# Spreading the next batch's attention over the current batch's feed-forward layer, one core of a Trainium2

## The chip, the core and the metric

The kernel runs on one core of one Trainium2 chip. The metric is device time in microseconds (us), from the first to the last instruction of the core; three runs were taken of the kernel before, and one more execution was profiled.

## The reference

Four batches of 512 tokens with 512 features go through a gated cross-attention and a gated feed-forward layer:

```python
x = x + jnp.tanh(g_xattn[0]) * _L0_xattn_ref(_layernorm(x, axis=-1), ctx_1024, ...)
x = x + jnp.tanh(g_ffn[0]) * _L0_ffn_ref(_layernorm(x, axis=-1), ...)
# _L0_xattn_ref: 16 heads of 32, layer norm of each head of q and k
q = _ln((x @ Wq + bq).reshape(b, s1, H, HD), qn_w, qn_b)
ctx = _attn(qT, k, v)                # softmax over 496 context rows
ctx = ctx + _attn(qT, k_dca, v_dca)  # and one over the last 16 rows
return ctx @ Wo + bo
# _L0_ffn_ref: weights are 4-bit codes with a scale for each 32 values
gate = jnp.einsum('th,nh->tn', xt, Wg)      # MLP_DIM = 4096
up = jnp.einsum('th,nh->tn', xt, Wu)
gelu = jnp.tanh(0.79788 * (gate + 0.044715 * gate ** 3)) * gate * 0.5 + gate * 0.5
out = jnp.einsum('tn,hn->th', gelu * up, Wd)
```

Within a batch the feed-forward layer needs the attention's result. The attention of the next batch needs nothing of the current batch.

## The kernel before

At the start all engines turn the 4-bit weights into pairs of f16 values (a high and a low part) and store them in HBM (`wscratch`). After that the work goes batch by batch, and the order on each engine is the order in which the code is written; semaphores couple the engines. The parts of a batch are:

- **Preparation**: `prepare(b, c)`, cut into 32 pieces: y and x are turned on TensorE, keys, values and queries are projected in f32, the heads are normalized on VectorE, and keys and queries are split into high and low f16 parts and turned.
- **Heads**: for each of 16 heads, four products of a 128-row tile of queries with all keys go to `ringA`, VectorE takes maxima of them (`tile_maxima`, L1222); four products with the maxima subtracted go to `ringB`, ScalarE takes exp of each twice (f32 at L612, f16 at L613), and the low part, the difference of the two, is made by GpSimd for two tiles (L450) and by VectorE for the other two (L1245); `weigh` (L821, L825) multiplies by the values into `ringO`, and VectorE sums and divides (L1252 to L1263).
- **Tail**: the context is turned (L858), projected with Wo (L870), added to x, normalized, split and turned (L894) into `xT`.
- **Feed-forward layer**: 32 chunks of 128 hidden features. A chunk has 24 matmuls for gate and up (L908, three f16 products for each of four k) into `ringB`, a Gelu on ScalarE (L655), a product with up on VectorE (L1345), a high part on ScalarE (L659) and a low part on GpSimd (L457), and then 12 matmuls of the down projection (L918), one chunk late. These accumulate over all 32 chunks in `ringO` and `ringT`, four banks of PSUM, and the output is added to x once, at the end (L1359).

The preparation of batch b + 1 already runs in the chunks of batch b, a piece after each `gate_up`. Heads and tail have the core for themselves, since they need the banks in which the feed-forward layer accumulates. Every load of a chunk's weights waits until the chunk that used the buffer is done (`weights`, two buffers each).

## Time and profile before

| | us |
|---|---|
| median of three runs (lowest, highest) | 2039.45 (2038.66, 2040.79) |
| span of the profiled execution | 2039.8 |
| TensorE busy | 1719.4 |
| VectorE busy | 966.6 |
| ScalarE busy | 843.5 |
| GpSimd busy | 326.9 |

The profiled execution has no time of its own beside its span; the span lies 0.35 above the median and inside the three runs. Busy time of TensorE is a union of modelled spans and says little on how fast it worked. The span divides into a start up to 277.66, four stretches of heads and tail (the first from 277.66 to 433.07, its work paired with no other), three stretches of feed-forward layer with preparation, and a last feed-forward layer alone from 1783.88 to the end.

### The profile page before, as it was taken

What the parts mean: (1) busy time and instruction counts of PE and PEld (TensorE: products, weight loads), DVE (VectorE), ACT (ScalarE), POOL (GpSimd) and SP (SyncE); (2) the same over time, 40 slices, a digit from 0 to 9 for tenths busy, and PEclk for the clock granted to TensorE, in tenths of its full rate; (3) what the DMA queues carried; (4) which work ended last, traced back from release to release, by engine and by line L of the source; (5) the groups of instructions that cost most, each with busy time, mean ns of one, the idle gap of its engine ahead of it and who ended that gap; (6) DMA issues with size and microseconds to landing.
All of it is one profiled execution on the core that took longest, in us unless ns stands there. A gap on an engine that the chain in (4) does not pass through costs nothing.

```text
span 2039.8 us, 30597 instructions
## 1 busy us (share of the span) xinstructions
PE 1719.4 (84%) x9560; PEld 879.0 (43%) x9560; DVE 966.6 (47%) x1899; ACT 843.5 (41%) x1296; POOL 326.9 (16%) x290
## 2 busy tenths in 40 slices
PE   1543667789999977889999977799999977799998
PEld 1321334544444434534444434444444445444443
DVE  4999868743452057633451068632541178610101
ACT  3996277622123247522223257431223277422222
POOL 1000013211111123211111123111111123111111
PEclk8555967789999977889999977889999967899999
DMA  7784100012223320022222220022233210023332
GB/s 240 261 271 152 42 1 0 1 47 80 75 93 93 94 89 0 1 62 78 78 92 95 83 84 0 1 78 78 67 104 93 72 68 0 1 88 100 100 108 87
DMA packets 82399, 161.08 MB, mean 79 GB/s; under 512 B 13728, under 2 KB 32672, under 8 KB 82304
## 3 DMA queue, kind: packets, MB, share of 16 engines
q1 hardware_dynamic: 82304, 159.84, 24.5%
q8 instruction: 56, 0.92, 0.2%
q14 instruction: 39, 0.32, 0.0%
HBM read 130.45 MB, written 29.36 MB: 78 GB/s over the span
## 4 chain that ended last, share of the span: by engine, by line
issue 68%; PE 19%; POOL 8%; ACT 2%; DVE 1%; POOLq 1%; DVEq 0%; ACTq 0%; PEldq 0%
PE ringB L908 9%; POOL phl L450 4%; POOL ihl L457 3%; PE ringO L918 2%; PE ringT L918 2%; PE ringO L821 2%; ACT phl L613 1%; PE ringA L755 1%; PE ringA L769 1%; PE ringA L780 1%; ACT pf L612 1%; PE ringB L810 0%; PE ringO L825 0%; DVE pmx L1222 0%; POOL rstd L440 0%
## 5 line engine op out<-in xcount | busy, mean ns | idle before, releaser
L908 PE MATMUL ringB<-xT,wgu 128*128 128x512 f16 x3072 | 693.0, 383 | 3.5 <-ACT xT L640 3.5
L908 PEld LDWEIGHTS ringB<-xT,wgu 128*128 128x128 f16 x3072 | 302.5, 99 | 372.3 <-issue 15.8
L1345 DVE SCALAR_TENSOR_TENSOR it<-ringB,mu,gl 128x512 f32<-128x512 f32 x128 | 96.1, 751 | 764.5 <-PE ringB L908 763.7
L457 POOL TENSOR_TENSOR ihl<-it,ihl 128x512 f16<-128x512 f32 x128 | 159.5, 1246 | 972.9 <-ACT ihl L659 972.9
L655 ACT ACTIVATE gl<-ringB,dg 128x512 f32<-128x512 f32 x128 | 88.0, 687 | 369.5 <-PE ringB L908 369.3
L612 ACT ACTIVATE pf<-ringB,exp_scale 128x512 f32<-128x512 f32 x256 | 179.4, 701 | 122.6 <-PE ringB L810 122.6
L450 POOL TENSOR_TENSOR phl<-pf,phl 128x512 f16<-128x512 f32 x128 | 147.7, 1154 | 439.5 <-ACT phl L613 439.2
L659 ACT ACTIVATE ihl<-it 128x512 f16<-128x512 f32 x128 | 80.6, 630 | 332.4 <-DVE it L1345 332.4
L1222 DVE TENSOR_REDUCE pmx<-ringA 128x32 f32<-128x512 f32 x256 | 164.0, 684 | 74.7 <-PE ringA L780 73.2
L918 PE MATMUL ringO<-wdn,ihl 128*128 128x512 f16 x768 | 186.6, 379 | 0.3 <-POOL ihl L457 0.3
L918 PE MATMUL ringT<-wdn,ihl 128*128 128x512 f16 x768 | 186.6, 379 | 0.0
L613 ACT ACTIVATE phl<-ringB,exp_scale 128x512 f16<-128x512 f32 x256 | 180.5, 705 | 0.0
L821 PE MATMUL ringO<-vv,phl 128*128 (+1 forms) x2048 | 177.4, 254 | 2.7 <-POOL phl L450 1.8
L810 PE MATMUL ringB<-qkT 98*128 (+1 forms) x256 | 103.9, 450 | 85.9 <-ACT phl L613 81.5
L821 PEld LDWEIGHTS ringO<-vv,phl 128*128 128x128 f16 x2048 | 155.0, 126 | 31.8 <-issue 27.0
L780 PE MATMUL ringA<-qkT 96*128 (+1 forms) x256 | 103.2, 481 | 27.7 <-DVE pmx L1222 10.5
L918 PEld LDWEIGHTS ringT<-wdn,ihl 128*128 128x128 f16 x768 | 75.1, 98 | 90.6
L918 PEld LDWEIGHTS ringO<-wdn,ihl 128*128 128x128 f16 x768 | 73.2, 98 | 91.7 <-issue 21.3
L1245 DVE TENSOR_TENSOR phl<-pf,phl 128x1024 f16<-128x1024 f32 x64 | 78.3, 1224 | 47.9 <-ACT phl L613 47.0
L696 PE MATMUL ringO<-identb,phl 128*128 128x128 bf16 x192 | 28.5, 302 | 77.4 <-ACT phl L485 77.4
L810 PEld LDWEIGHTS ringB<-qkT 98*128 (+1 forms) x256 | 24.7, 105 | 141.6 <-issue 105.6
L825 PE MATMUL ringO<-vd,phl 128*128 (+1 forms) x512 | 81.6, 252 | 0.0
(195 smaller groups left out, 1782.3 us busy)
## 6 DMA issues: line engine op xcount, KB each, us to landing
wgu<-wscratch SPq DMA_DIRECT2D x128, 512.0 KB, 4.0
wdn<-wscratch SPq DMA_DIRECT2D x128, 256.0 KB, 2.7
wscratch<-xnT SPq DMA_DIRECT2D x32, 512.0 KB, 2.9
wscratch<-xnT SPq DMA_DIRECT2D x32, 256.0 KB, 2.2
phl<-L_ffn_gate_W_packed_dram SPq DMA_DIRECT2D x32, 128.0 KB, 2.7
phl<-n_L_ffn_up_W_packed_dram SPq DMA_DIRECT2D x32, 128.0 KB, 2.8
xn<-in_x_dram SPq DMA_DIRECT2D x4, 1024.0 KB, 5.2
x_sb<-in_x_dram SPq DMA_DIRECT2D x4, 1024.0 KB, 5.4
```

Of the source, the lines that this page charges most:

```text
L450: i = pool.tensor_tensor(phl[:, n, 1, k, :], pf[:, k, :], phl[:, n, 0, k, :], ALU.subtract)
L457: pool.tensor_tensor(ihl[:, n, 1, :], it[:, n, :], ihl[:, n, 0, :], ALU.subtract).then_inc(s_il, 1)
L612: act.activation(pf[:, k, :], ringB[:, k % R, :], ACT.Exp, scale=exp_scale[:, 0:1])
L613: act.activation(phl[:, n, 0, k, :], ringB[:, k % R, :], ACT.Exp, scale=exp_scale[:, 0:1]).then_inc(sb_free, 1)
L655: act.activation(gl[:, n, :], ringB[:, 0, :], ACT.Gelu_apprx_tanh, scale=dg[:, bass.ds(c, 1)]).then_inc(g_free, 1)
L780: pe.matmul(ringA[:, tt % R, :], qT[0:QW, bass.ds(h, 1), tt * P:(tt + 1) * P].rearrange("p a t -> p (a t)"), kT[0:QW, bass.ds(h, 1), :].re ...
L810: pe.matmul(ringB[:, k % R, :], kT[0:KW, bass.ds(h, 1), k * P:(k + 1) * P].rearrange("p a t -> p (a t)"), qT[0:KW, bass.ds(h, 1), :].rearr ...
L821: pe.matmul(ringO[:, 0, tt * VW:(tt + 1) * VW], phl[:, n, l, k, tt * P:(tt + 1) * P], vv[:, k, bass.ds(h, 1), :].rearrange("p a w -> p (a ...
L908: i = pe.matmul(ringB[:, m, :], w[:, wl, m, k, :], xT[:, xl, k, :], start=(k == 0 and e == 0), stop=(k == KT - 1 and e == 2))
L918: i = pe.matmul(acc(tt), ihl[:, n, il, tt * P:(tt + 1) * P], w[:, wl, :], start=(first and e == 0), stop=(stop and e == 2))
L1222: dve.tensor_reduce(pmx[:, tt, :], ringA[:, tt % R, :].rearrange("p (g k) -> p g k", k=DCA), AX.X, ALU.max).then_inc(sa_free, 1)
L1345: dve.scalar_tensor_tensor(it[:, n, :], ringB[:, 1, :], mu[:, bass.ds(c, 1)], gl[:, n, :], ALU.mult, ALU.mult).then_inc(s_it, 1)
```

## The change

The whole attention of batch b + 1 (preparation, heads, tail) is cut into 192 steps (`attention(a, p)`), and the feed-forward layer of batch b into 192 half units (`feed_forward(u)`); each engine's program alternates between the two, written out in full. Banks 0 to 3 of PSUM belong to the feed-forward layer and 4 to 7 to the attention (`MB` maxima, `SB` scores, `OB` and `OB + 1` outputs and projections), with a pair of semaphores (`full`, `free`) for each bank. The first batch's attention has no partner, and its maxima and scores use banks 1 and 0 as second banks.

```diff
+NB = 4
+NBLK = NC // NB
+HB = 6 * NB
+NHU = HB * NBLK
+PACE = 7
+P_Y, P_X = 0, 9
+P_KV, P_Q = 2, 18
+P_TK, P_TQ = 28, 38
+P_HEAD = 48
+P_C, P_J1, P_J0 = 155, 158, 162
+P_C3 = 169
+P_J, P_J2, P_J3 = 171, 172, 173
+P_L = 184
+MB, SB, OB = 4, 5, 6
+def head_step(p):
+    return divmod(p - P_HEAD, PACE)
...
+            for p in range(NHU):
+                attention(0, p)
+            for u in range(B * NHU):
+                feed_forward(u)
+                if u < (B - 1) * NHU:
+                    attention(u // NHU + 1, u % NHU)
```

A head starts every 7 steps. On TensorE (n, o = head_step(p)):

```diff
+                if o == 1 and 0 <= n < H:
+                    turn_max(n)
+                h, k = (n, o // 2 - 1) if o else (n - 1, TT - 1)
+                if o % 2 == 0 and 0 <= h < H:
+                    scores(h, k)
+                if o in (0, 1, 3, 5) and 0 <= n + 1 < H:
+                    scores_max(n + 1, (0, 1, 3, 5).index(o))
+                if o >= 3 and 0 <= n - 1 < H:
+                    weigh(n - 1, o - 3)
```

On VectorE the maxima follow their product in the same step, and a head's sums and division are made in two halves:

```diff
+                if o in (0, 1, 3, 5) and 0 <= n + 1 < H:
+                    tile_maxima(n + 1, (0, 1, 3, 5).index(o))
+                    if o == 5:
+                        negated_maxima(n + 1)
+                if o in (4, 6) and 0 <= n - 1 < H:
+                    head_out(n - 1, o // 2 - 2)
```

Four chunks make a block of 24 half units: 16 of gate and up (6 matmuls each), 8 of down (6 each). The down projection accumulates over one block only, in the same banks 0 to 3, and VectorE adds it to x after each block. ScalarE takes no Gelu; it is made of a Square, a Tanh and three passes of VectorE:

```diff
+                    if part == 0:
+                        dve.wait_ge(s_sq3, g + 1)
+                        dve.scalar_tensor_tensor(it[:, g % FR, :], it[:, g % FR, :], 1.0, ps[:, bank, :],
+                                                 ALU.add, ALU.mult).then_inc(s_u, 1)
+                    if part == 1:
+                        dve.wait_ge(s_t, g + 1)
+                        dve.scalar_tensor_tensor(it[:, g % FR, :], it[:, g % FR, :], 1.0, ps[:, bank, :],
+                                                 ALU.add, ALU.mult).then_inc(free[bank], 1)
+                    if part == 2:
+                        dve.drain()
+                        dve.wait_ge(full[bank + 1], ffn_unit(b, c // NB, bank + 1, n) + 1)
+                        dve.scalar_tensor_tensor(it[:, g % FR, :], it[:, g % FR, :], INNER, ps[:, bank + 1, :],
+                                                 ALU.mult, ALU.mult).then_inc(free[bank + 1], 1)
...
+                if 0 <= b < B and r >= HB - TT:
+                    tt = r - (HB - TT)
+                    dve.wait_ge(full[tt], ffn_unit(b, i, tt, 2) + 1)
+                    t = dve.scalar_tensor_tensor(x_sb[:, b % R, tt, :], ps[:, tt, :], out_scale[:, 0:1],
+                                                 x_sb[:, b % R, tt, :], ALU.mult, ALU.add)
```

Moved to GpSimd are the low parts of all four tiles of a head (L450 has two), the splitting of the values (`split_values`, from VectorE) and the adding of the output bias to x. The two value products of the last key tile become one matmul of 194 columns. The down weights of four chunks come in one load of 1 MB, where each chunk had a load of 256 KB; the gate and up weights of a chunk are loaded as soon as its up product is done.

TensorE in the middle of a head, before: products of a head with keys (`ringB`, L810, and `ringA`, L780), maxima turned (L803), and no feed-forward work.

```order
L779 REGISTER_ALU
L780 MATMUL ringA<-qkT 128x512
L779 REGISTER_ALU
L780 MATMUL ringA<-qkT 128x512
L809 REGISTER_ALU
L810 MATMUL ringB<-qkT 128x512
L809 REGISTER_ALU
L810 MATMUL ringB<-qkT 128x512
L800 REGISTER_ALU
L801 REGISTER_ALU
L803 MATMUL ringT<-ident16,mneg 2x128 x4
```

TensorE after, in the same part of the program (L998 is gate and up, L880 and L863 the products of a head, L902 the values, `ps` all of PSUM):

```order
L998 MATMUL ps<-xT,wgu 128x512 x6
L871 MATMUL ps<-ident16,mneg 2x128 x4
L863 MATMUL ps<-qkT 128x512
L998 MATMUL ps<-xT,wgu 128x512 x6
L880 MATMUL ps<-qkT 128x512
L998 MATMUL ps<-xT,wgu 128x512 x6
L863 MATMUL ps<-qkT 128x512
L902 MATMUL ps<-vv,phl 128x194
L902 MATMUL ps<-vv,phl 128x97 x6
L902 MATMUL ps<-vv,phl 128x194
```

Six matmuls of the feed-forward layer now stand ahead of each step of a head.

VectorE before, one head: four maxima (`pmx`), the negated maxima, sums, division, and the low part of two tiles (L1245).

```order
L1222 TENSOR_REDUCE pmx<-ringA 128x32
L1227 ISA
L1228 TENSOR_REDUCE mneg<-pmx 128x4
L1229 TENSOR_SCALAR mneg<-pmx 128x4
L1249 ISA
L1252 TENSOR_REDUCE osum<-ringO 128x128 x2
L1254 RECIPROCAL orec<-ringO 128x8
L1257 TENSOR_TENSOR odiv<-osum,orec 128x256
L1263 ISA
L1263 TENSOR_TENSOR xn<-odiv 128x4x32
L1244 REGISTER_ALU
L1245 TENSOR_TENSOR phl<-pf,phl 128x1024
```

VectorE after, in the same part (`it` is the feed-forward layer's, L1358, L1362 and L1367 its three passes):

```order
L1358 SCALAR_TENSOR_TENSOR it<-it,ps 128x512
L1247 TENSOR_REDUCE pmx<-ps 128x32
L1362 SCALAR_TENSOR_TENSOR it<-it,ps 128x512
L1247 TENSOR_REDUCE pmx<-ps 128x32
L1367 SCALAR_TENSOR_TENSOR it<-it,ps 128x512
L1247 TENSOR_REDUCE pmx<-ps 128x32
L1262 TENSOR_REDUCE osum<-ps 128x128
L1263 RECIPROCAL orec<-ps 128x4
L1265 TENSOR_TENSOR odiv<-osum,orec 128x128
L1269 TENSOR_TENSOR xn<-odiv 128x2x32
L1247 TENSOR_REDUCE pmx<-ps 128x32
L1255 TENSOR_REDUCE mneg<-pmx 128x4
```

The low part has gone, sums and division come in halves, and a pass of the feed-forward layer stands ahead of most of the maxima.

## Rows read from the trace of the kernel before

**Rows 1.** Windows by stage; counts of instructions in brackets.

```profile
core 0: us, PE busy (x) PEld busy (x) DVE busy (x) ACT busy (x) POOL busy (x), PEclk, DMA share, GB/s
277.66:433.07 155.41, 118.71 (x912) 70.71 (x913) 111.92 (x218) 95.29 (x162) 38.73 (x34) 0.75 0.01 1
433.07:728.25 295.18, 293.13 (x1380) 137.43 (x1380) 92.12 (x159) 75.09 (x107) 41.86 (x33) 0.99 0.27 84
728.25:883.61 155.36, 115.83 (x909) 70.14 (x909) 110.68 (x216) 94.04 (x161) 38.73 (x34) 0.76 0.08 28
...
1629.36:1783.88 154.52, 115.40 (x909) 70.75 (x909) 111.12 (x216) 95.14 (x161) 38.73 (x34) 0.77 0.07 24
1783.88:2039.80 255.92, 250.31 (x1152) 112.87 (x1152) 26.75 (x36) 62.68 (x80) 36.92 (x32) 0.99 0.30 96
```

**Rows 2.** Timeline of PE: start us, us, what, idle before; feed-forward layer 0 begins.

```profile
433.07 7.95 PE L908 MATMUL ringB<-xT,wgu 128*128 128x512 f16 x24 [0.93 <-ACT xT L640]
```

**Rows 3.** Timeline of PE near the end of that stretch.

```profile
722.03 0.60 PE L780 MATMUL ringA<-qkT 96*128 96x512 f16 x2 [2.05 <-ACT qkT L562]
```

**Rows 4.** Timeline of PE, one chunk of the last feed-forward layer.

```profile
1813.72 5.34 PE L908 MATMUL ringB<-xT,wgu 128*128 128x512 f16 x24
1818.90 1.46 PE L918 MATMUL ringO<-wdn,ihl 128*128 128x512 f16 x6
...
1821.49 5.34 PE L908 MATMUL ringB<-xT,wgu 128*128 128x512 f16 x24
```

**Rows 5.** Timeline of PE, values of the first batch's last head.

```profile
409.40 0.52 PE L821 MATMUL ringO<-vv,phl 128*128 128x97 bf16 x8
...
409.84 0.52 PE L821 MATMUL ringO<-vv,phl 128*128 128x97 bf16 x8
```

**Rows 6.** Groups of PE, 433.07 to 883.61: count, busy us, mean ns, idle before.

```profile
L803 PE MATMUL ringT<-ident,mneg 128*2 128x128 f16 x64 | 7.8, 259 | 3.2 <-DVE mneg L1229 3.2
L870 PE MATMUL ringA<-wo,xnT 128*128 128x512 f32 x16 | 7.4, 597 | 0.0
...
L894 PE MATMUL ringT<-ident,ihl 128*128 128x128 f16 x32 | 4.2, 309 | 6.7 <-DVE ihl L1332 6.4 <-ACT xT L640 0.3
...
L858 PE MATMUL ringT<-ident,xn 128*128 128x128 f32 x16 | 2.5, 293 | 0.0
```

**Rows 7.** Groups of ScalarE, 433.07 to 883.61.

```profile
L612 ACT ACTIVATE pf<-ringB,exp_scale 128x512 f32<-128x512 f32 x64 | 44.9, 701 | 30.9 <-PE ringB L810 30.9
```

**Rows 8.** Groups of ScalarE, whole span.

```profile
L655 ACT ACT_TABLE_LOAD x19 | 24.4, 1283 | 60.2 <-PE ringB L908 60.2
```

**Rows 9.** Groups of VectorE, 433.07 to 883.61.

```profile
L1222 DVE TENSOR_REDUCE pmx<-ringA 128x32 f32<-128x512 f32 x64 | 41.0, 684 | 18.4 <-PE ringA L780 18.0 <-issue 0.3
L1345 DVE SCALAR_TENSOR_TENSOR it<-ringB,mu,gl 128x512 f32<-128x512 f32 x32 | 24.0, 751 | 180.3 <-PE ringB L908 180.0 <-issue 0.3
L1245 DVE TENSOR_TENSOR phl<-pf,phl 128x1024 f16<-128x1024 f32 x16 | 19.6, 1224 | 11.5 <-ACT phl L613 11.3
L1252 DVE TENSOR_REDUCE osum<-ringO 128x128 f32<-128x384 f32 x32 | 16.2, 545 | 4.4 <-PE ringO L825 4.4
```

**Rows 10.** Groups of VectorE, 204 to 277.66, where GpSimd has one short instruction.

```profile
L1176 DVE TENSOR_TENSOR phl<-phl,kwb 128x512 f32<-128x512 f32 x4 | 2.8, 692 | 0.3
```

**Rows 11.** Timeline of all engines, GpSimd and VectorE side by side.

```profile
548.67 1.64 POOL L457 TENSOR_TENSOR ihl<-it,ihl 128x512 f16<-128x512 f32 x1 [10.05 <-ACT ihl L659]
...
549.37 1.49 DVE L1176 TENSOR_TENSOR phl<-phl,kwb 128x512 f32<-128x512 f32 x1
```

**Rows 12.** Groups of GpSimd, 433.07 to 883.61.

```profile
L450 POOL TENSOR_TENSOR phl<-pf,phl 128x512 f16<-128x512 f32 x32 | 36.9, 1154 | 93.9 <-ACT phl L613 93.8
```

**Rows 13.** The page's DMA issues; KB each, median us to landing.

```profile
wgu<-wscratch SPq DMA_DIRECT2D x128, 512.0 KB, 4.0
wdn<-wscratch SPq DMA_DIRECT2D x128, 256.0 KB, 2.7
```

**Rows 14.** Timeline of all engines at the end.

```profile
2033.08 1.46 PE L918 MATMUL ringT<-wdn,ihl 128*128 128x512 f16 x6
```

More of the change, by code:

```diff
@@ L661, in batch @@
[L661 to L672 removed]
+                                       ps16[:, bank, 0:512].rearrange("p (k t) -> p k t", k=KT),
@@ L675, in _ @@
+            for p in range(NHU):
+                attention(0, p)
+            for u in range(B * NHU + HB):
+                feed_forward(u)
+                if u < (B - 1) * NHU:
+                    attention(u // NHU + 1, u % NHU)
         @block.tensor
@@ L947, in _, with scores_max @@
-            with pe.Fori(0, B - 1) as b:
-                batch(b, False)
-            batch(B - 1, True)
+                    e.then_inc(full[bank], 1)
+                def scores_max(h, tt):
+                    if tt == 0:
+                        for which in range(2):
+                            src, unit = qk_unit(a, which, h // 2)
+                            pe.wait_ge(free[src], unit + 1)
+                    bank, unit = maxima_unit(a, h, tt)
+                    emptied(bank, unit)
+                    pe.matmul(ps[:, bank, :], qT[0:QW, h, tt * P:(tt + 1) * P], kT[0:QW, h, :],
+                              start=True, stop=True).then_inc(full[bank], 1)
@@ L1100, in _, with attention @@
             dve.drain()
-            def prepare(b, c):
+            def attention(a, p):
                 def head_roots(v):
```

1280 lines of the change are left out of this document (616 added, 664 removed).

## The prediction

> **What bounds the kernel now.** I read the windows by stage first [rows 1]. In a feed-forward stretch TensorE is busy for 293.1 of 295.2 us at a granted clock of 0.99 (its upper level, 2.4 GHz), and the other engines wait for it. In heads and tail it is busy for some 116 of 155 us, at a mean of 0.76: it goes back and forth between 2.4 and 1.2 GHz, and no engine is full (VectorE 111, ScalarE 94, GpSimd 39 us). ScalarE loses 30.9 us there waiting for a product to take the exp of [rows 7]: a chain through four engines sets this part. So the kernel alternates between a stage bound by TensorE and one bound by latency. One batch period is (1783.88 - 433.07) / 3 = 450.3 us [rows 1], three times; around it stand 433.1 us of start and first attention and 255.9 us of last feed-forward layer, together 2039.8, the span. The median is 0.35 lower.
>
> **TensorE's work in a merged batch.** A merged batch can't be shorter than its TensorE work at 2.4 GHz. A chunk takes 1821.49 - 1813.72 = 7.77 us, of which gate and up 5.18, 216 ns a matmul [rows 4]; 32 chunks are 248.6. The stretch with preparation has 295.2; less 248.6, less 2.6 for its first 24 matmuls at the lower clock (7.95 against 5.34 [rows 2, 4]), less a wait of 2.05 [rows 3], less four products of head 0 (0.9) leaves 41.0 for the preparation. Heads: 128 products of 512 columns at 0.216 are 27.6; the values take 0.44 for 10 matmuls of 97 columns, once for each of 64 tiles, 28.2 [rows 5]. The change has 6 of 97 and 2 of 194 columns, the same 970, so I keep 28.2. Turning the maxima shows 7.8 at mixed clocks, 5 taken [rows 6]. Tail: the projection 2 x 7.4 (ringB has as much as ringA), turns 2.5, and 4.2 at the low clock, so 2.1 [rows 6]: 19.4. Sum: 248.6 + 41.0 + 60.8 + 19.4 = 370 us. Against 450.3 that is 80 us less for each of three periods, 241 in all, if TensorE never waits.
>
> **Do the other engines fit in 370?** VectorE has 92.1 + 110.7 = 203 per period [rows 1]. Two more passes per chunk at 0.75 add 48; adding the output after each of 8 blocks instead of once, 28 more passes, adds 21; the low parts leave (-19.6); splitting values leaves (20 passes of at most 0.69 [rows 10], taken as -11), the bias too (-3); sums in halves repeat the fixed cost of four small operations, some +9, going by 545 ns for 384 elements [rows 9]. Sum 247. ScalarE: 75 + 94 = 169, plus 32 passes at 0.7 [rows 7], about 190. The table loads [rows 8] go: the changed program holds one. GpSimd: 42 + 39 = 81, plus 32 low parts at 1.154 (37) [rows 12], 20 operations of the split and 4 of the bias at about as much (28): 145. The trace has no GpSimd split; bounds are 14 (VectorE's own price) and 40. Nobody but TensorE is near 370.
> By ScalarE: Activation LUTs, Table sets, of the Trainium skill, Tanh and Exp share a set, a switch costs 2.66 us with its drain; the trace shows 1.283 for the load.
>
> **What waiting is left.** Each bank of the heads has one buffer now. I went through one head cycle of seven steps: TensorE 7 x 1.295 (six matmuls at 0.216) + 60.8 / 16 = 12.9 us. VectorE in it: four maxima 2.7 [rows 9], negated maxima and sums some 3.1, feed-forward passes 3.9 to 4.7, together about 10.5. Two maxima products stand in adjacent steps (o = 0 and 1). Count from the start of step o = 0. VectorE begins the second half of a head's sums at 0.2 and needs 1.3; its feed-forward pass waits for ScalarE's, which stands behind two exps of 0.7, until about 2.0 to 2.3, and takes 0.75; the maxima take 0.68: 3.5 to 3.8. TensorE wants the bank after 1.73 + 1.30 + 0.25 = 3.3. It waits 0.2 to 0.5, and with a port wait (below) about 1. All TensorE work queued behind that product waits too. I take 0.75 a head, 12 a batch; the floor is 0.
> In preparation steps 18 to 31 VectorE has eight normalizations of three passes (0.69, and one at 1.49, [rows 10, 11]), 23 us, two root chains of some 4, queries, sums and low parts 9, feed-forward 8: 48, against 14 x 1.295 + 13.7 of query projections + 3.6 of turns = 35 on TensorE. VectorE gets 12 us behind; the two pairs of feed-forward banks let it be about three to five steps late, some 5. Behind its passes wait the free banks of gate and up. With GpSimd's double split of the last tile (8 x 1.15 = 9 us) ahead of a low part that the down matmuls of step 20 need, I take 7 + 3 = 10 for the preparation. The tail has ample slack: 0. So a merged batch is 370 + 22 = 392, and three save 3 x (450.3 - 392) = 175.
>
> **The port.** The trace shows VectorE and GpSimd in each other's way: the add of L1176 takes 692 ns where GpSimd is idle and 1.49 us beside a low part, which itself takes 1.64 instead of 1.154 [rows 10, 11, 12]. After the change GpSimd is busy 145 of 392 us, 37%, and VectorE has about 140 operations of this kind (norms, small products of the division). At 37% of half of 1.154 each, that is 30 us on VectorE: 277, still below 370. Were each to wait out a whole 1.154, it would be 247 + 161 = 408, and VectorE would bound.
> SBUF — State Buffer, SBUF: two separate sides, of the Trainium skill has this as an exclusive lock: a VectorE operation with two SBUF inputs and a GpSimd operation block each other for their whole length. By that rule, the trace agrees; moving work onto GpSimd is then no free relief.
>
> **The two ends.** First attention: its banks stay double; VectorE loses 1.22 and gains 0.56 a head [rows 9], GpSimd gains two low parts, 4.6 of some 8 us. The bounds are -16 (ScalarE's 6.4 us of work a head and small gaps) and +16 (the port on each head); I take 5 less. The last feed-forward layer: before, 255.9. TensorE's 248.6, and the end after its last matmul, 2039.8 - 2034.5 = 5.3 [rows 14], shrinks by two passes to about 3.5. But 1 MB of down weights takes 2.7 + 3 x 1.3 = 6.6 us by the slope between 256 and 512 KB [rows 13]; a gate load issued 5.2 us after it shares 1.4 us with it, lands 5.4 after issue and is wanted after 5.2: 0.2 to 1 for each of 7 blocks, 4 taken. Sum 256, no change. In the merged batches each step is longer than 1.8 us, so both loads hide; without that cover they cost the same 4 each.
>
> **Sum.** 2039.8 - 175 - 5 = 1860; less 0.35 for the median it stays 1860.
>
> **Rivals.**
> (1) TensorE hardly waits: the five steps of slack absorb VectorE's lag. A batch is 370 to 380: 1795 to 1829 with the first attention as above. For it: VectorE's 247 of 370. Against: adjacent maxima products on a single bank. Chance 0.18.
> (2) My forecast, batch 380 to 405: 1829 to 1900. Chance 0.54.
> (3) VectorE and the port bind. A batch of 408 gives 2039.8 - 3 x 42.3 - 5 = 1908; up to 440, 2004. For it: the 1.49 above. Against: most VectorE work reads PSUM, and maxima keep 684 ns beside GpSimd's low parts in the heads now [rows 9]. Chance 0.22.
> (4) Slower: the single maxima bank works in lockstep. For each of 64 maxima products TensorE would find VectorE behind a feed-forward pass and a port wait, 0.75 + 1.154 = 1.9 us, 122 a batch: 370 + 122 = 492, 2039.8 + 3 x 41.7 = 2165. It decides from 80 / 64 = 1.25 us each. Against: two of four products have two steps between them, 2.6 us of feed-forward matmuls as cover. Chance 0.04.
> About 0.02 remains, in or around no change. A measurement of this kernel tells 0.2% (4 us) from nothing; faster by more than that has 0.94, within it 0.01, slower 0.05.
> The range of 1795 to 1925 holds (1), (2) and the lower third of (3), eight in ten; likeliest case alone, 1829 to 1900.
>
> **What would show it.** Three merged stretches of 380 to 405 us from the first gate matmul of one batch to that of the next, granted clock 0.99 or 1.0 all through, TensorE's idle time before L863 (behind VectorE's `pmx`) about 12 us a batch, and before L998 or L1014 in the first 40 steps some 10. VectorE busy for 250 to 280 a batch, GpSimd near 145. Last stretch 252 to 260. The prediction is wrong if the merged batch is over 405, with idle time before L998 instead of L863 (VectorE then bounds), if the clock falls in it, or if single instructions (L1247, L998) take longer than before, since I price all of them as they were.

## The result and the profile after

The changed kernel takes 1897.6 us (median of 4, 1895.6 to 1898.3), beside 2040.1 for the kernel before (2038.7 to 2042.2): ratio 0.9301, 95% interval 0.9288 to 0.9315. The profiled execution has a span of 1893.9 us. The page's sums of busy time:

```profile
PE 1633.5 (86%) x9048; PEld 830.4 (44%) x9048; DVE 1200.7 (63%) x2299; ACT 911.5 (48%) x1405; POOL 554.0 (29%) x513
...
PE 46%; DVE 24%; DVEq 6%; issue 5%; ACT 3%; POOL 3%; POOLq 2%; DMA 1%; SPq 0%; ACTq 0%
```

The second line is the chain that ended last. TensorE has 46% of it and VectorE 24%; that alone doesn't say where, so the windows by stage come next: first attention, three merged batches, last feed-forward layer (they answer to [rows 1]).

```profile
274.65:449.26 174.61, 127.87 (x787) 75.88 (x786) 122.09 (x246) 98.86 (x162) 75.96 (x66) 0.72 0.01 4
449.26:844.00 394.74, 376.56 (x2160) 189.53 (x2161) 257.48 (x474) 190.04 (x298) 136.38 (x123) 0.99 0.20 63
844.00:1242.67 398.67, 377.48 (x2162) 189.66 (x2160) 258.06 (x475) 190.04 (x298) 136.41 (x123) 0.99 0.22 71
1242.67:1641.80 399.13, 378.09 (x2162) 190.43 (x2160) 258.25 (x475) 190.16 (x298) 136.42 (x123) 0.98 0.22 69
1641.80:1893.90 252.10, 248.85 (x1153) 112.56 (x1151) 90.83 (x129) 65.19 (x96) 36.95 (x32) 1.00 0.33 105
```

The merged batches are where the time came from: 3 x 450.3 became 1192.5, 158.3 us less. The start is 3.0 shorter (the first maxima product is at 274.65 instead of 277.66), the last layer 3.8. But the first attention, in which nothing is merged, went from 155.4 to 174.6: 19.2 us were given back. The sum is -158.3 - 3.0 - 3.8 + 19.2 = -145.9, which is the difference of the spans; the medians differ by 142.5. The 3.0 of the start need no cause: experiments 1, 2, 3, 9 and 10, in which nothing ahead of that product is edited, reach it between 274.6 and 277.3. The two questions left are what those 19.2 us are, and what is left inside a merged batch.

**Inside a merged batch.** Three windows of the first one: preparation, heads, tail.

```profile
449.26:547.00 97.74, 89.58 (x378) 42.96 (x379) 63.37 (x120) 32.73 (x50) 29.30 (x30) 0.95 0.15 44
547.00:790.00 243.00, 232.99 (x1512) 120.20 (x1511) 167.84 (x306) 141.96 (x223) 98.07 (x85) 1.00 0.22 70
790.00:844.00 54.00, 53.98 (x274) 26.38 (x273) 26.27 (x50) 15.35 (x26) 9.01 (x8) 1.00 0.21 69
```

TensorE is idle for 8.2 us in the preparation, at a mean granted clock of 0.95, for 10.0 in the heads, and not at all in the tail. TensorE's groups over the whole batch say whom it waits for (count, busy us, mean ns, idle before them):

```profile
L998 PE MATMUL ps<-xT,wgu 128*128 128x512 f16 x768 | 185.4, 383 | 0.8 <-ACT xT L692 0.8
L1014 PE MATMUL ps<-wdn,ihl 128*128 128x512 f16 x384 | 93.3, 383 | 3.7 <-POOL ihl L543 3.7
...
L863 PE MATMUL ps<-qkT 96*128 96x512 f16 x64 | 24.5, 383 | 7.6 <-DVE pmx L1247 7.4
...
L852 PE MATMUL ps<-ident,cat 128*98 128x128 f16 (+1 forms) x128 | 9.6, 226 | 6.7 <-ACT qkT L654 3.6 <-DVE cat L1239 3.0
```

The maxima products (L863) wait for VectorE to empty their single bank, the down products (L1014) once for GpSimd, the turns of the queries and keys (L852) for ScalarE and VectorE.

**At the turn of a batch.** The second and third merged batch are 4 us longer than the first. VectorE's timeline of the second has a wait that the first has not; below it stands SyncE's queue at that time, and then a group of TensorE in the second batch, the projections of keys and values:

```profile
859.98 2.47 DVE L1276 BATCH_NORM_STATS2 bst<-x_sb 128x6 f32<-128x512 f32 x4 [8.10 <-DMA x_sb<-in_x_dram]
```

```profile
844.62 2.76 SPq L460 DMA_DIRECT2D out_dram<-x_sb  x4
854.55 0.39 SPq L387 DMA_DIRECT2D x_sb<-in_x_dram  x1
854.99 0.50 SPq L431 DMA_DIRECT2D wgu<-wscratch  x1
```

```profile
L826 PE MATMUL ps<-wkv,qkT 128*128 128x512 f32 x32 | 16.8, 651 | 2.4 <-DVE phl L1206 2.4
```

The statistics wait for x, whose load waits until the previous batch's results have left the same buffer, and the next gate weights are queued behind it. VectorE's program goes in order, so while it waits it doesn't empty the banks of the projections, and TensorE stands idle before them: 2.4 us in the second batch, 3.4 in the third, nothing in the first.

**In the first attention.** VectorE's groups from 290 to 400 us with one of TensorE's below them, and then two places of the timelines. L1265 is the product of the division, L1269 the addition of its two parts into `xn` (the recorded text of experiment 5 calls it a copy); both read two operands in SBUF.

```profile
L1247 DVE TENSOR_REDUCE pmx<-ps 128x32 f32<-128x512 f32 x49 | 32.4, 687 | 1.9
L1265 DVE TENSOR_TENSOR odiv<-osum,orec 128x128 f32<-128x128 f32 x25 | 21.6, 863 | 2.3
L1262 DVE TENSOR_REDUCE osum<-ps 128x128 f32<-128x384 f32 x24 | 13.3, 554 | 16.0 <-PE ps L902 16.0
L1269 DVE TENSOR_TENSOR xn<-odiv 128x64 f32<-128x64 f32 x25 | 13.0, 519 | 1.9
L1256 DVE TENSOR_SCALAR mneg<-pmx 128x4 f16<-128x4 f32 x13 | 5.2, 399 | 0.0
...
L863 PE MATMUL ps<-qkT 96*128 96x512 f16 x49 | 25.4, 518 | 12.0 <-DVE pmx L1247 12.0
```

```profile
343.40 1.15 POOL L530 TENSOR_TENSOR phl<-pf,phl 128x512 f16<-128x512 f32 x1 [1.80 <-ACT phl L674]
343.55 1.15 DVE L1265 TENSOR_TENSOR odiv<-osum,orec 128x128 f32<-128x128 f32 x1
...
426.30 0.29 DVE L1265 TENSOR_TENSOR odiv<-osum,orec 128x128 f32<-128x128 f32 x1
426.67 0.23 DVE L1269 TENSOR_TENSOR xn<-odiv 128x64 f32<-128x64 f32 x1
```

The same division takes 1.15 us beside a GpSimd low part and 0.29 when GpSimd is idle; it starts 0.15 us after GpSimd's and ends 0.15 after it. The mean over 25 of them is 0.863, and even the negation of 4 numbers a partition has a mean of 399 ns. The place isn't a matter of chance: all 24 divisions that begin in this window meet a low part, and 12 of them begin 0.15 us after it. Operations that read PSUM (L1247, 687 ns; L1262, 554) have the times that they have in experiment 4 without the low parts (686, 554).

### The profile page after: what moved, and what is told of

Read it like the earlier page. It is cut to its first block, busy times and chain, and to the rows that moved or that the text cites. A ratio compares the mean times of both kernels' runs of the same rounds, so it can differ in the third digit from the quotient of the medians.

```text
span 1893.9 us, 25905 instructions
## 1 busy us (share of the span) xinstructions
PE 1633.5 (86%) x9048; PEld 830.4 (44%) x9048; DVE 1200.7 (63%) x2299; ACT 911.5 (48%) x1405; POOL 554.0 (29%) x513
## 3 DMA queue, kind: packets, MB, share of 16 engines
q8 instruction: 70, 1.15, 0.2%
## 4 chain that ended last, share of the span: by engine, by line
PE 46%; DVE 24%; DVEq 6%; issue 5%; ACT 3%; POOL 3%; POOLq 2%; DMA 1%; SPq 0%; ACTq 0%
PE ps L998 20%; PE ps L1014 13%; DVE xn L1269 4%; DVE odiv L1265 4%; PE ps L902 3%; PE ps L924 3%; DVE pmx L1247 3%; DVE osum L1262 2%; PE ps L863 2%; PE ps L880 2%; DVEq L1251 1%; DVE phl L1231 1%; DVE it L1367 1%; DVEq L1264 1%; DVE phl L1233 1%
## 5 line engine op out<-in xcount | busy, mean ns | idle before, releaser
L998 PE MATMUL ps<-xT,wgu 128*128 128x512 f16 x3072 | 720.8, 381 | 1.4 <-ACT xT L692 0.8
L998 PEld LDWEIGHTS ps<-xT,wgu 128*128 128x128 f16 x3072 | 298.8, 98 | 335.6 <-issue 21.8
L530 POOL TENSOR_TENSOR phl<-pf,phl 128x512 f16<-128x512 f32 x256 | 296.3, 1158 | 493.7 <-ACT phl L674 493.4
L1014 PE MATMUL ps<-wdn,ihl 128*128 128x512 f16 x1536 | 363.5, 381 | 11.3 <-POOL ihl L543 11.3
L673 ACT ACTIVATE pf<-ps,exp_scale 128x512 f32<-128x512 f32 x256 | 175.8, 687 | 255.3 <-PE ps L880 249.6
L543 POOL TENSOR_TENSOR ihl<-it,ihl 128x512 f16<-128x512 f32 x128 | 151.3, 1182 | 431.9 <-ACT ihl L749 431.3
L1247 DVE TENSOR_REDUCE pmx<-ps 128x32 f32<-128x512 f32 x256 | 174.4, 688 | 87.7 <-PE ps L863 78.3
L1014 PEld LDWEIGHTS ps<-wdn,ihl 128*128 128x128 f16 x1536 | 148.7, 98 | 177.2 <-POOL ihl L543 12.8
L1358 DVE SCALAR_TENSOR_TENSOR it<-it,ps 128x512 f32<-128x512 f32 x128 | 87.6, 684 | 138.9 <-ACT it L738 138.1
L674 ACT ACTIVATE phl<-ps,exp_scale 128x512 f16<-128x512 f32 x256 | 174.3, 681 | 0.0
L902 PE MATMUL ps<-vv,phl 128*128 128x97 bf16 (+1 forms) x2048 | 173.8, 235 | 0.0
L902 PEld LDWEIGHTS ps<-vv,phl 128*128 128x128 f16 x2048 | 146.1, 108 | 62.5 <-issue 14.5
L1262 DVE TENSOR_REDUCE osum<-ps 128x128 f32<-128x384 f32 x128 | 71.0, 555 | 109.8 <-PE ps L902 107.8
L863 PE MATMUL ps<-qkT 96*128 96x512 f16 x256 | 106.9, 418 | 37.1 <-DVE pmx L1247 36.5
L1362 DVE SCALAR_TENSOR_TENSOR it<-it,ps 128x512 f32<-128x512 f32 x128 | 87.6, 685 | 79.2 <-ACT it L742 79.1
L880 PE MATMUL ps<-qkT 98*128 98x512 f16 x256 | 107.5, 420 | 11.6 <-ACT qkT L660 10.1
L1269 DVE TENSOR_TENSOR xn<-odiv 128x64 f32<-128x64 f32 x128 | 91.0, 711 | 9.9 <-issue 0.4
```

The costliest lines, as they stand in the source:

```text
L530: pool.tensor_tensor(phl[:, h % R, 1, k, :], pf[:, k, :], phl[:, h % R, 0, k, :], ALU.subtract).then_inc(s_pl, 1)
L543: pool.tensor_tensor(ihl[:, c % NB, 1, :], it[:, g % FR, :], ihl[:, c % NB, 0, :], ALU.subtract).then_inc(s_il, 1)
L673: act.activation(pf[:, k, :], ps[:, bank, :], ACT.Exp, scale=exp_scale[:, 0:1])
L674: act.activation(phl[:, h % R, 0, k, :], ps[:, bank, :], ACT.Exp, scale=exp_scale[:, 0:1]).then_inc(free[bank], 1)
L863: pe.matmul(ps[:, bank, :], qT[0:QW, h, tt * P:(tt + 1) * P], kT[0:QW, h, :], start=True, stop=True).then_inc(full[bank], 1)
L880: pe.matmul(ps[:, bank, :], kT[0:KW, h, k * P:(k + 1) * P], qT[0:KW, h, :], start=True, stop=True).then_inc(full[bank], 1)
```

## The experiments

Each is an edit of the changed kernel. The whole times are medians. The stages come from each kernel's one profiled execution (from the first maxima product and the first gate matmuls), so they are good to two microseconds or so and the whole times decide.

| kernel | whole us | ratio to before (95%) | first attention | merged batches |
|---|---|---|---|---|
| changed kernel | 1897.6 | 0.9288-0.9315 | 174.6 | 394.7, 398.7, 399.1 |
| 1 first order | 1887.6 | 0.9237-0.9275 | 164.3 | 396.3, 397.3, 399.7 |
| 2 first lows | 1901.1 | 0.9299-0.9332 | 175.6 | 396.6, 397.4, 401.6 |
| 3 maxima late | 1877.3 | 0.9180-0.9214 | 175.9 | 388.9, 392.4, 392.4 |
| 4 no lows | 1839.8 | 0.8995-0.9050 | 144.9 | 386.5, 391.4, 388.8 |
| 5 lows unread | 1887.9 | 0.9235-0.9268 | 179.2 | 390.4, 397.3, 393.3 |
| 6 split late | 1903.5 | 0.9319-0.9350 | 174.4 | 396.8, 399.3, 399.4 |
| 7 x early | 1900.4 | 0.9299-0.9330 | 174.9 | 397.5, 396.8, 396.4 |
| 8 gelu | 1910.0 | 0.9344-0.9384 | 174.6 | 399.7, 401.8, 402.4 |
| 9 order and lows | 1892.2 | 0.9271-0.9299 | 159.8 | 397.0, 396.7, 398.1 |
| 10 both gains | 1871.5 | 0.9164-0.9189 | 164.7 | 389.0, 392.3, 389.3 |
| 11 both, x early | 1870.5 | 0.9157-0.9182 | 166.4 | 391.4, 391.3, 389.6 |

**1. The order of before in the first attention.** The change spread a head's scores, weighing and sums over seven steps in every batch; here the first attention alone has the scores of the last tile, all weighing and both halves of the sums together at step 6, and the second quarter of the output projection behind the last head instead of ahead of its scores.

```diff
-                if o % 2 == 0 and 0 <= h < H:
+                if o % 2 == 0 and 0 <= h < H and (a or o):
                     scores(h, k)
+                if a == 0 and o == 6 and 0 <= n < H:
+                    scores(n, TT - 1)
...
+                if a == 0 and o == 6 and 0 <= n - 1 < H:
+                    for tt in range(TT):
+                        weigh(n - 1, tt)
```

> Only the first batch's attention changes: TensorE issues the third and fourth product of a head one after the other and only then all value matmuls of the head before, and the projection of tile 1 moves behind the last head's products. Measured so far in the changed kernel: 174.6 us from the first maxima product to the first feed-forward matmul, 155.4 before. Theory ORDER (the added 19 us come from value matmuls and projections, at the lower clock, ahead of products that ScalarE waits for): 155 to 162, total 12 to 19 us lower (about 1881). Theory PORT (they come from VectorE and GpSimd blocking each other, since GpSimd has four low parts a head): 170 to 176, total within 5 us of the changed kernel's 1897.6. Merged batches unchanged under both (394.7, 398.7, 399.1).

First attention 164.3 instead of 174.6, the whole 10 us less: between the two theories' ranges. So about half of the 19.2 us goes with the order. But it doesn't go by TensorE's order alone. VectorE's division (L1270 there, between 290 and 400 us) falls to a mean of 480 ns from 863 although GpSimd makes the same low parts: only 14 of 28 divisions meet one, where it was all 24. VectorE's busy time in the stage falls from 122.1 to 104.3 us. How much of the 10 us is fewer meetings, and how much is the order in itself, no run separates: none has this order without the low parts.

**2. VectorE's share of the low parts back, in the first attention.** Tiles 2 and 3 of each head's low parts in one VectorE operation, as in the kernel before.

```diff
+                if o == 2 and a in DV and 0 <= n - 1 < H:
...
+                    dve.tensor_tensor(phl[:, (n - 1) % R, 1, 2:TT, :], pf[:, 2:TT, :], phl[:, (n - 1) % R, 0, 2:TT, :],
+                                      ALU.subtract).then_inc(s_pd, 1)
```

> Only the first batch's attention changes: VectorE makes the low parts of tiles 2 and 3 of a head in one pass of 1.22 us, as before the change, GpSimd those of tiles 0 and 1. Theory PORT: the division's product (863 ns on average in the first attention, 0.29 where GpSimd is idle) falls below 500 ns, VectorE is ahead again, and the stretch from 174.6 us falls to 160 to 166; total 9 to 15 lower. Theory ORDER: the stretch stays at 172 to 178, since VectorE gains what it lost to the port and gives it back for the low parts; total within 4 us of 1897.6.

No gain: 175.6, where the theory of order had put it. The division doesn't fall below 500 ns either (738 between 290 and 400), but the addition and the negation lose nothing any more (225 and 162 ns). The wait before the maxima products falls (12.0 to 1.1 us between 290 and 400), but a wait of 13.0 takes its place:

```profile
L1362 DVE TENSOR_TENSOR phl<-pf,phl 128x1024 f16<-128x1024 f32 x12 | 14.6, 1216 | 0.0
...
L927 PE MATMUL ps<-vv,phl 128*128 128x97 bf16 (+1 forms) x392 | 48.0, 287 | 13.0 <-DVE phl L1362 13.0
```

**3. The maxima one step later.** Steps 0, 2, 3 and 5 of a head, on TensorE and VectorE, instead of 0, 1, 3 and 5, in all batches.

```diff
-                if o in (0, 1, 3, 5) and 0 <= n + 1 < H:
-                    scores_max(n + 1, (0, 1, 3, 5).index(o))
+                if o in (0, 2, 3, 5) and 0 <= n + 1 < H:
+                    scores_max(n + 1, (0, 2, 3, 5).index(o))
```

> In every batch the second maxima product of a head is one step later (steps 0, 2, 3, 5 in place of 0, 1, 3, 5), so that the adjacent pair falls where VectorE has no sums and division to make. Theory BANK (TensorE's wait for the single maxima bank comes from the pair 0 and 1, right behind a division): the 7.6 us idle before the maxima products in the heads of a merged batch (11 waits, longest group of that stretch) fall to under 2, a merged batch gets 5 to 7 us shorter, three of them 15 to 21, total about 1880. Theory SPREAD (the wait comes wherever VectorE is late, since it is 70% busy): the idle time moves to the pair 2 and 3 and stays between 5 and 10 us, total within 5 us of 1897.6. The first attention may change by up to 3 us either way.

The largest gain of a single edit that keeps the work: 20 us, 5.8, 6.3 and 6.7 in the three merged batches. In the heads of the first one:

```profile
L863 PE MATMUL ps<-qkT 96*128 96x512 f16 x64 | 24.4, 381 | 0.8 <-DVE pmx L1247 0.4
```

That wait was 7.6. There is still one bank, and two of the four products still stand in adjacent steps, now 2 and 3. Before the first of an adjacent pair VectorE used to have the second half of a head's sums (steps 6 and 0); at step 2 those are done. So it was not the single bank in itself, but what VectorE had in hand when the pair came. Experiment 4 adds the other half: with the steps left as they are and no low parts beside VectorE, the same wait is 0.0.

**4. No low parts of the attention weights.** GpSimd makes none; TensorE multiplies the high part twice, so its count of products stays.

```diff
-                    pool.tensor_tensor(phl[:, h % R, 1, k, :], pf[:, k, :], phl[:, h % R, 0, k, :],
-                                       ALU.subtract).then_inc(s_pl, 1)
+                    pool.sem_inc(s_pl, 1)
```

> Leaves out GpSimd's low parts of the attention weights in all batches (256 passes of 1.16 us); TensorE multiplies the high part twice, so its work is the same. It measures what these passes cost by the port and by being late. Theory PORT as main cost of the merged batches: the division's product and sum fall from 0.71 to about 0.25 us, VectorE's busy time in a merged batch falls from 256 to about 235, TensorE's idle time in the heads from 10 us to under 3, a merged batch from 394.7 to 387; the first attention falls by 12 or more. Theory that the port is only a small part: VectorE's times fall the same way, but a merged batch loses under 3 us, since TensorE was busy all the while, and the first attention under 6.

57.8 us less: 29.7 in the first attention, 25.8 in the merged batches. VectorE's own work is the same, and so are its times when nobody is in the way:

```profile
L1264 DVE TENSOR_TENSOR odiv<-osum,orec 128x128 f32<-128x128 f32 x31 | 9.1, 292 | 2.9
L1268 DVE TENSOR_TENSOR xn<-odiv 128x64 f32<-128x64 f32 x31 | 7.0, 225 | 2.7 <-issue 0.4
...
L1255 DVE TENSOR_SCALAR mneg<-pmx 128x4 f16<-128x4 f32 x14 | 2.3, 161 | 0.0
```

Against the rows of the changed kernel that is 0.57, 0.29 and 0.24 us for each. Two divisions, two additions and one negation a head make 2.0 us of a head's 8.7. The granted clock is 0.86 between 290 and 400 instead of 0.70, so the products are shorter too (L862 440 ns, L863 was 518). But this run also takes away whatever waited for the low parts. The next one separates the two.

One thing more can be read here. Over a whole stage the three operations lose 1.8 us a head in the first attention and 1.7 in the first merged batch, nearly the same. Without the low parts the first attention is 29.7 us shorter and that merged batch 8.2. So what VectorE loses is the same in both stages; what it costs differs, I take it because TensorE has other work meanwhile in the second.

**5. The same work on GpSimd, read by nobody.** As 4, with a subtraction of the same size between constant weights into a spare tile.

```diff
                     pool.sem_inc(s_pl, 1)
+                    pool.drain()
+                    pool.tensor_tensor(spare[:, :], wo[:, k, :], wo[:, (k + 1) % KT, :], ALU.subtract)
```

> As the kernel that leaves out the low parts of the attention weights (1839.8 us; first attention 144.9 us, merged batches 386.5, 391.4 and 388.8), but GpSimd now does a subtraction of the same size in their place, between constant weights and into a tile that nobody reads; the low parts are still left out of the result, and nothing waits for GpSimd's instruction. Theory PORT (what GpSimd costs here is what VectorE loses beside it): VectorE's division (L1265) is again near 0.86 us in the first attention and its copy into xn (L1269) near 0.5, the first attention is 168 to 176 us, the merged batches 392 to 399, the whole near 1890. Theory CHAIN (the cost is in waiting for GpSimd's result before the weighing and before the next exponentials): VectorE's means may rise, but the first attention stays at 145 to 150 us and the whole at 1838 to 1848. A value between, 1850 to 1880, splits the 55 us between the two.

The port theory holds (VectorE's losses are in the addition into `xn` now, 1111 ns, rather than in the division, so which operation pays is a matter of timing): of the 57.8 us 48.1 are back, with nothing waiting for these subtractions. They are somewhat too dear for a copy of the low parts: both inputs are 32-bit here, and one takes 1.300 us instead of 1.162. That goes with a first attention of 179.2, longer than in the changed kernel and above the 176 of the theory:

```profile
L1271 DVE TENSOR_TENSOR xn<-odiv 128x64 f32<-128x64 f32 x24 | 26.7, 1111 | 1.8
...
L1267 DVE TENSOR_TENSOR odiv<-osum,orec 128x128 f32<-128x128 f32 x23 | 12.4, 539 | 2.1
...
L1258 DVE TENSOR_SCALAR mneg<-pmx 128x4 f16<-128x4 f32 x12 | 3.3, 273 | 0.0
...
L533 POOL TENSOR_TENSOR spare<-wo 128x512 f16<-128x512 f32 x47 | 61.1, 1300 | 48.7 <-ACT phl L676 46.9
```

In the merged batches 14.3 of the 25.8 us come back. The unread instruction stands in a luckier place there: VectorE is busy for 243.2 us in the first of them, against 257.5 in the changed kernel and 234.6 in experiment 4, so most of its loss isn't reproduced. How the other 11.5 us divide between that and waits for the low parts I can't say.

**6. GpSimd's double split later.** The second value set's split moves from step 16, where it stood ahead of the last tile's, to step 24, and the additions of the output bias from steps 10 to 13 to steps 26 to 29 (not among the lines shown).

```diff
-                    if tt == TT - 1:
-                        split_values(vv[:, TT, :, :], vald.rearrange("p (h d) -> p h d", h=H))
...
+                if p == 24:
+                    pool.drain()
+                    split_values(vv[:, TT, :, :], vald.rearrange("p (h d) -> p h d", h=H)).then_inc(s_v, 1)
```

> GpSimd's split of the second value set, which stood ahead of the low part of the feed-forward's activation and for which TensorE waited 3.7 us in each merged batch, is moved to step 24 (and the bias additions behind it). Theory PREP (that wait is real time on TensorE): the wait before the down products goes, merged batches 391.0, 395.0, 395.4, the whole 1886 to 1888. Rival SHIFT (VectorE and ScalarE are late there too, so another wait takes its place within the same steps): the wait before the down products is replaced by one before another product, and the whole stays within 3 us of 1897.6.

The wait before the down products is gone, and the kernel is 6 us slower. In the preparation of the first merged batch:

```profile
L1001 PE MATMUL ps<-xT,wgu 128*128 128x512 f16 x180 | 44.0, 392 | 2.5 <-DVE x_sb L1379 1.7 <-ACT xT L695 0.8
L855 PE MATMUL ps<-ident,cat 128*98 128x128 f16 x64 | 5.5, 244 | 5.8 <-DVE cat L1242 3.5 <-ACT qkT L657 2.3
```

L855, the turn of queries and keys, waits 5.8 here instead of 4.4 (L852 in the changed kernel), L1001 1.7 more, and in the heads L855 has 4.6 behind VectorE's `cat`, where it had 2.2. VectorE is busy for 67.0 us in this window instead of 63.4. Its groups show where: the small operations of the queries' inverse roots (L1183, L1185 and L1187; 226, 225 and 226 ns in the changed kernel).

```profile
L1183 DVE TENSOR_TENSOR nv<-hrs 128x64 f32<-128x64 f32 x6 | 3.1, 509 | 0.4
...
L1185 DVE TENSOR_TENSOR nv<-nv 128x64 f32<-128x64 f32 x6 | 2.3, 380 | 0.4
L1187 DVE SCALAR_TENSOR_TENSOR hrs<-nv,hrs 128x64 f32<-128x64 f32 x6 | 2.3, 380 | 0.4
```

In experiment 7, where the additions of the bias are moved and the split isn't, the same three take 385, 380 and 379 ns. So the moved additions alone make most of it: they now stand beside these roots and the queries' normalization. It is the shift that the rival named, and more than that; what moving the split alone would do wasn't run. Of the 5.2 us by which the profiled span is longer, 3.1 are in the merged batches and 2.4 in the start, which lies within the spread of the other starts.

**7. x earlier.** x of the batch after next goes into `xn` first, before the results are stored, and a second time into its buffer. Since the buffer is filled later now, the additions of the output bias move to steps 26 to 29 here too.

```diff
+                    if c == NC - 2 and b + 2 < B:
+                        sp.wait_ge(s_l2, (b + 2) * TT)
+                        load_xn(b + 2)
```

> The rows of x of the batch after next are loaded a second time, into the tile of the normalised rows, before the previous batch's results are stored, so that VectorE's statistics wait for no store. Theory QUEUE (the second and third merged batch are 4 us longer than the first because the load of x stands behind the stores of the results): they become 394 to 396 each and the whole 1889 to 1891; VectorE's wait of 8.1 us at step 3 of the batch goes. Rival WEIGHTS (it is the load of the gate weights, still behind x in the same queue, or the colder clock at the turn of a batch): the wait of VectorE goes and the two batches stay at 398 to 399, the whole within 2 us of 1897.6.

The wait of 8.1 us is gone, and the second and third batch lose 1.9 and 2.7 of their 4; but the first gains 2.8, and the second load of x at the start puts the first maxima product at 281.5, 6.8 later. The whole is no better. That doesn't acquit the load of x: the wait before the projections of keys and values (2.4 and 3.4 us) is gone in the second and third batch, but the moved additions of the bias bring in their own cost, as in experiment 6. VectorE is busy for 261.2 to 262.3 us a batch instead of 257.5 to 258.3. The edit changes two things, of which only one was meant.

**8. The gelu back.** One pass of ScalarE and one of VectorE a chunk, with the function table changed between gelu and exp.

```diff
-                        act.activation(it[:, g % FR, :], ps[:, bank, :], ACT.Square,
-                                       scale=dsq[:, c:c + 1]).then_inc(s_sq3, 1)
...
+                        act.activation(it[:, g % FR, :], ps[:, bank, :], ACT.Gelu_apprx_tanh,
+                                       scale=dg[:, c:c + 1]).then_inc(free[bank], 1)
```

> The activation of the feed-forward layer is again one gelu pass of ScalarE and one pass of VectorE a chunk, as in the kernel before, in place of the square, the tanh and three passes of VectorE. It takes 32 x (0.684 + 0.720 - about 0.7) = 22 us of ScalarE and 32 x 2 x 0.684 = 44 us of VectorE out of a merged batch, and adds loads of ScalarE's function table wherever gelu and the exponential alternate, two a chunk, 64 a batch, near 1.3 us each (83 us). Theory TABLE (the change had to leave the gelu because of the loads): ScalarE goes from 190 to 250 us a batch, the exponentials arrive late, and a merged batch is 5 to 40 us longer, the whole 1910 to 2010. Rival VECTOR (VectorE is the engine whose lateness TensorE feels, and ScalarE has room for the loads): the waits before the maxima products go, merged batches 386 to 392, the whole 1870 to 1890.

1910.0, the lower edge of the first theory; its second and third merged batch are only 3 us longer than in the changed kernel, under the 5 of that theory. Both mechanisms are there. VectorE falls from 257 to 210 us a batch, and TensorE's wait for it before the maxima products from 7.6 to 1.8; the loads put a larger one in its place (in the heads of the first merged batch; the loads over the whole batch):

```profile
L859 PE MATMUL ps<-qkT 96*128 96x512 f16 x64 | 24.5, 383 | 1.8 <-DVE pmx L1243 1.7
L876 PE MATMUL ps<-qkT 98*128 98x512 f16 x63 | 24.1, 383 | 11.5 <-ACT phl L674 7.7 <-ACT qkT L660 3.9
...
L738 ACT ACT_TABLE_LOAD x21 | 26.9, 1283 | 0.4
L673 ACT ACT_TABLE_LOAD x20 | 25.7, 1283 | 8.0 <-PE ps L876 7.7
```

41 loads, not 64, and 52.6 us of ScalarE. A switch of the table costs its load and hardly more: ScalarE's timeline between 560 and 640 us has 13 of them, and the next pass begins 0.01 us after each load, the load 0.02 us after the pass before it where it waits for nothing. The prediction's 2.66 us, with a drain, isn't borne out. Two more passes a chunk on VectorE were thus the cheaper way, by 12 us in all.

**9. Edits 1 and 2 together,** in the first attention:

```diff
+DV = (0,)
...
+                if a == 0 and o == 6 and 0 <= n < H:
+                    scores(n, TT - 1)
```

> In the first attention alone the order of the kernel before (164.3 us alone) together with VectorE's share of the low parts (175.6 alone, against 174.6 in the changed kernel). Theory BOTH (the two edits cost more together than apart, and nothing else in the first attention was changed that costs time): the first attention is 154 to 158 us, as the 155.4 of before, the whole near 1880. Rival THIRD (something else that the change brought, the division in two halves per head and its copy, each of which can wait for a GpSimd instruction, makes the rest): 162 to 166 us, the whole 1887 to 1890.

The profile has 159.8 for the first attention, nearer to the 155.4 of before than either edit alone: in this order the weighing doesn't wait for VectorE's joint low part (0.0 before L927, 13.0 in experiment 2), and neither divisions nor additions meet GpSimd any more:

```profile
L1295 DVE TENSOR_TENSOR odiv<-osum,orec 128x128 f32<-128x128 f32 x28 | 8.2, 293 | 2.9 <-issue 0.4
...
L1299 DVE TENSOR_TENSOR xn<-odiv 128x64 f32<-128x64 f32 x28 | 6.3, 226 | 2.4 <-issue 0.4
```

It lies between the ranges of the two theories. But the profiled execution was the fastest of four (1884.1 to 1895.5), and the median of 1892.2 isn't below that of edit 1. So I don't call the rest settled.

**10 and 11. The edits that gained, together; then with x early again,** without the second load at the start.

```diff
-                if o in (0, 1, 3, 5) and 0 <= n + 1 < H:
+                if o in (0, 2, 3, 5) and 0 <= n + 1 < H:
...
+                if a == 0 and o == 6 and 0 <= n < H:
+                    scores(n, TT - 1)
...
-                    dve.wait_ge(s_x, a * 16 + 16)
+                    dve.wait_ge(s_xl if a else s_x, a * 16 if a else 16)
```

The last two lines are number 11's alone; it also has the additions of the bias at steps 26 to 29 in the merged batches, as 6 and 7 have.

> The two edits that gained, together: the maxima at steps 0, 2, 3 and 5 of a head (merged batches 388.9, 392.4, 392.4) and the order of the kernel before in the first attention (164.3 us). If they add up, the first attention is 164 to 166, the merged batches as with the later maxima alone, the whole 1866 to 1869. If the later maxima undo the order (in that order the tiles' scores stand together and VectorE's maxima come in a gap): first attention 168 or more, the whole over 1871.

> As the kernel with the two edits together, and x of each merged batch's attention is loaded into the tile of the normalised rows before the previous batch's results are stored, this time without a second load at the program's start (which put the first maxima product 6.8 us later). Theory QUEUE: the second and third merged batch are 2 to 4 us shorter, the first and the start are unchanged, the whole 4 to 8 us less than with the two edits alone. Rival: with less idle time left elsewhere, the wait for x was already under other work, 0 to 2 us less.

Number 10 has both savings in its stages (164.7; 389.0, 392.3, 389.3), a span of 1864.6 and a median of 1871.5, 26 us below the changed kernel and 0.918 of the kernel before. Over its five runs (1866.3 to 1874.5) it lies above what I expected, and its interval just overlaps with that of edit 3 alone. Number 11 is the same within its measurement: its second batch is 1.0 shorter, its third 0.3 longer, its first 2.4 longer. The wait before the projections of keys and values, 3.8 and 3.2 in number 10, is gone, and VectorE is busy for 4 us more a batch, so this isn't a clean test of the load of x either. Both beat the changed kernel and the one before.

## Why the prediction was right, and where it was off

**What held.** The forecast case came out: three merged stretches of 394.7 to 399.1 in a range of 380 to 405, with the whole at 1897.6, 38 us above the 1860 but in the range. VectorE has 257 to 258 us a batch, between my 247 without the port and my 277 with it; but both terms were too high, since experiment 4 has 234.6 and the low parts add 22.9, not 30. ScalarE has 190.0 (190), GpSimd 136 (145). The wait before L863 is 7.6 us (12), and the wait before L1014 is behind GpSimd's `ihl`, 3.7 (3), both where I had put them: experiment 3 removes the first by moving the adjacent pair, experiment 4 by leaving out the low parts. The clock wasn't at 0.99 all through, as I had said: it is 0.95 in the preparation. Rival 3, VectorE as the bound, would have shown waits before L998: it has 0.8.

**The sum.** From 1860 to the span of 1893.9 are 34 us: 24.2 from the first attention, 16.5 from the merged batches, -3.0 from the start, -3.9 from the last layer. The median lies another 3.7 above that span. Two edges in my rivals are off by 5, since I left out the first attention's 5 us in them: a batch of 380 gives 1824, not 1829, and rival 4 gives 2160, not 2165. Neither changes the forecast.

**The step that failed: "First attention: its banks stay double; ... I take 5 less."** It is 19.2 more, outside my bounds of 16 both ways. I named the port as the upper bound and then took a value near the other end, on the ground that VectorE gets rid of 1.22 us a head. It does, and VectorE's sum is still 122.1 against 111.9 before [rows 1]: what left in low parts came back in operations that wait for GpSimd's, 1.8 us a head over the stage by experiment 4. In the kernel before, only the negation met GpSimd there, and lost 0.3. So some 1.5 us a head came in against 0.66 net of work that went. This stage is a chain through four engines, so each such wait is on the path; TensorE then works less densely, its granted clock in this stage is 0.72 instead of 0.75, and it is busy for 127.9 us with work that took 118.7 [rows 1], where experiment 4, at 0.83, needs 106.9. Experiments 4 and 5 show the port; 1 shows that 10 of the 19.2 us hang on the order of the steps, which I hadn't counted at all. The two aren't independent, since the order also decides how often VectorE and GpSimd meet, and their shares don't add up to 19.2. That the new order would be worse here even without meetings is not shown: experiment 4 has it and is shorter than the kernel before, 144.9 against 155.4.

**The term that was too small: TensorE's 370 us.** It is busy for 376.6, 377.5 and 378.1, 22 us more in three batches; its idle time is 18.2, 21.2 and 21.0 instead of 22, 5.6 less. I had priced every matmul at 2.4 GHz, although [rows 2] showed the first ones of a stage at the lower level. The window of the preparation has a granted clock of 0.95: 0.05 of its 89.6 busy us is 4.5 of the 6.6. The remaining 2 I can't place. That the idle time was right as a sum was luck, for its parts weren't: VectorE behind in the preparation, which I took for 7, hardly shows before L998; 6.7 us before L852, the turns of queries and keys, weren't in my account.

**What I overlooked: the load of x.** I went past SyncE's queue in the turn of a batch, where the load waits for the stores of the results. The wait (8.1 us on VectorE) was in no term. TensorE is idle for some 3 us more in the second and third batch than in the first, and busy for 0.9 and 1.5 more; of the idle time 2.4 and 3.4 us are the wait before the projections of keys and values, behind VectorE. Experiments 7 and 11 take that wait away and gain nothing in the whole, but they also move the additions of the bias, so they don't price it. In kernels 1, 2 and 9, whose merged batches have the same order, the first takes 396.3 to 397.0, the second 396.7 to 397.4 and the third 398.1 to 401.6, so part of the 4 us is that this one first batch came out short. What a load of x in time would gain by itself stays open.

**The last layer: 252.1, not 256.** The 4 us that I took for late down weights don't exist:

```profile
wgu<-wscratch SPq DMA_DIRECT2D x128, 512.0 KB, 3.5
wdn<-wscratch SPq DMA_DIRECT2D x32, 1024.0 KB, 5.2
```

1 MB lands in 5.2 us, not in the 6.6 of my estimate from two medians of [rows 13] that were themselves taken in other traffic. In that stretch TensorE is idle for 252.10 - 248.85 = 3.3 us, and those are the end after its last matmul, as estimated (3.5).

**The price of the port.** A division that begins 0.15 us after a low part ends 0.15 us after it, so 0.29 us becomes 1.15. By SBUF — State Buffer, SBUF: two separate sides, of the Trainium skill, an operation of VectorE with two inputs in SBUF and an instruction of GpSimd that reads SBUF exclude each other for their whole length; the trace agrees. My error wasn't the rule but its price: I spread the loss evenly, "37% of half of 1.154 each". Priced like that, a division in the first attention would lose 0.31 us, with GpSimd busy for 58.0 of 110 us. It lost 0.57, since every one of them met a low part, half of them near its beginning: semaphores set the moments at which both engines start, and they repeat from head to head.

## What to carry to other kernels

An order of steps that is used in two stages should be priced in each: where another engine's work covers the waits, a microsecond lost on VectorE cost about a quarter of what it cost in the stage without that cover (8.2 against 29.7 us for the same low parts). Work moved onto GpSimd has a second price, paid by each short VectorE operation between SBUF tiles that stands beside it; on a path through both engines take a good part of GpSimd's instruction for each, not a share by chance. And before moving an instruction that causes a wait, ask what it will stand beside: moving the maxima by one step gained 20 us, moving the split and the additions of the bias lost 6. An edit that is forced to move a second thing tests both.

## What was not expected of the hardware

A VectorE operation on 4 numbers a partition (L1256) takes 161 ns alone and has a mean of 399 ns beside GpSimd: the loss goes by the length of GpSimd's instruction, not by its own. GpSimd's low part of a head keeps its time on the average, 1.162 us beside these operations and 1.154 before [rows 12]; those of the feed-forward layer (L543) take up to 1.66. 256 GpSimd instructions of 1.30 us whose results nobody reads cost this program 48 us on top of 1840.
